# Spacing GpSimd's indirect transfers, first fetches from ScalarE's queue, and second-layer loads, norms and down weights moved forward in a two-layer decoder with routed experts

**Profiler page.** One profiled execution on the slowest core, in us unless ns is written; L12 is line 12 of the kernel. 1 busy time (PEld: TensorE's weight loads), 2 busy tenths in 40 slices (PEclk: granted clock), 3 DMA queues, 4 the chain that ended last, 5 costly groups with the idle time before them and its releaser, 6 DMA issues. The chain is left out here.

```text
span 1444.8 us, 29452 instructions
## 1 busy us (share of the span) xinstructions
PE 1157.7 (80%) x10340; PEld 924.1 (64%) x10341; DVE 489.7 (34%) x1215; ACT 521.8 (36%) x1308; POOL 419.5 (29%) x521
## 2 busy tenths in 40 slices
PE   4988889868695069899947888888763599999998
PEld 2666767756353047676736667676542598989997
DVE  1255543555641012222233444554327300000223
ACT  2324433334131023333315555665430243333342
POOL 2022121121237731477441444121105300020143
PEclk9888988967698579999979999999755899999999
DMA  4011059900433323454440000000017564555573
GB/s 137 16 45 30 16 197 352 341 2 1 177 109 109 113 63 115 120 149 141 131 148 1 17 17 16 2 2 1 1 42 306 184 215 151 180 178 176 165 242 117
DMA packets 106677, 163.44 MB, mean 113 GB/s; under 512 B 16816, under 2 KB 86048, under 8 KB 104864
## 3 DMA queue, kind: packets, MB, share of 16 engines
q1 hardware_dynamic: 83344, 124.41, 26.4%
q0 software_dynamic: 9696, 26.75, 5.8%
q10 hardware_dynamic: 13536, 10.83, 2.3%
HBM read 100.87 MB, written 61.08 MB: 112 GB/s over the span
## 5 line engine op out<-in xcount | busy, mean ns | idle before, releaser
L2220 PE MATMUL bank<-m_XGT,m_w 128*128 128x128 f32 x1248 | 153.6, 283 | 4.4 <-issue 2.2
L2220 PEld LDWEIGHTS bank<-m_XGT,m_w 128*128 128x128 f32 x1248 | 149.2, 199 | 6.1 <-issue 4.5
L2234 PE MATMUL bank<-m_w,m_HT 128*128 x624 | 141.2, 379 | 0.0
L2071 ACT ACTIVATE m_HT<-bank,m_b 128x128 f32<-128x128 f32 x312 | 89.0, 369 | 108.3 <-PE bank L2220 73.2
L2234 PEld LDWEIGHTS bank<-m_w,m_HT 128*128 128x128 f32 x624 | 115.9, 191 | 14.2
L1311 PE MATMUL bank<-m_W,m_XGT 128*128 x316 | 110.8, 474 | 3.7 <-issue 2.8
L1015 POOL DMA_INDIRECT GA<-ys,r_pos x64 | 62.2, 972 | 101.6 <-DVE m_Y L1253 76.3
L2031 POOL DMA_INDIRECT m_GA<-ys,r_pos x32 | 31.6, 989 | 177.2 <-SPq L1989 168.5
L1184 ACT ACTIVATE m_XGT<-bank 128x256 f32<-128x256 f32 x79 | 30.3, 383 | 120.1 <-DVE m_Y L1253 88.4
L1311 PEld LDWEIGHTS bank<-m_W,m_XGT 128*128 128x128 f32 x316 | 55.4, 195 | 23.0 <-issue 6.3
L1133 POOL DMA_INDIRECT xs<-X,r_pos x64 | 62.4, 975 | 25.6 <-issue 15.2
(11 more groups left out here) (345 smaller groups left out, 2398.9 us busy)
## 6 DMA issues: line engine op xcount, KB each, us to landing
m_w<-in_m_w SPq DMA_DIRECT2D x47, 1024.0 KB, 5.4
m_XG<-xs SPq DMA_DIRECT2D x118, 128.0 KB
xs<-zeros SPq DMA_DIRECT2D x1, 10112.0 KB, 33.6
ys<-zeros SPq DMA_DIRECT2D x1, 10112.0 KB, 49.8
ys<-m_Y ACTq DMA_DIRECT2D x79, 128.0 KB
m_W<-in_w SPq DMA_DIRECT2D x2, 2816.0 KB, 14.5
xs<-zeros SPq DMA_DIRECT2D x1, 4992.0 KB, 47.9
ys<-zeros SPq DMA_DIRECT2D x1, 4992.0 KB, 34.2
```

Of the source, the lines that this page charges most:

```text
L2071: last = nc.scalar.activation(HT[:, b % 2, at, :], BU[i][:, c * P:(c + 1) * P], ACT.Gelu, bias=b1[:, b % WB, at:at + 1])
L2220: last = nc.tensor.matmul(BU[i][:, c * P:(c + 1) * P], w1[:, b, m, lo:lo + P], XGT[:, b % 2, m * P:(m + 1) * P], start=m == 0, stop=m == K ...
L2234: last = nc.tensor.matmul(BY[b % 2][:, 0:DIM], HT[:, b % 2, c, :], w2[:, bass.ds(e, 1), c, :], start=c == 0, stop=c == CH - 1)
```

**Timings so far.**

| | before |
|---|---|
| median of 3 runs | 1445.8 us (1440.53 to 1446.75) |
| the profiled execution | 1446.67 us, span 1444.8 us |
| mean granted TensorE clock | 0.875 of full speed |
| TensorE busy | 1157.7 us (80%) |
| VectorE, ScalarE, GpSimd busy | 489.7, 521.8, 419.5 us |
| moved by the DMA engines | 163.44 MB, mean 113 GB/s |

**Reference program.**

```python
x = _layernorm(x + _L0_attn_ref(x, ...))            # linear attention, 16 heads
x = _layernorm(x + _L0_xattn_ref(x, ctx_2048, ...)) # cross attention
x = _layernorm(x + _L0_ffn_ref(x, ...))             # 16 experts of inner width 176, 4 per token, and 2 shared ones
x = _layernorm(x + _L1_attn_ref(x, ...))            # causal attention, 16 heads on 4
x = _layernorm(x + _L1_xattn_ref(x, ctx_2048, ...)) # cross attention, 32 heads
x = _layernorm(x + _L1_ffn_ref(x, ...))             # 8 experts of inner width 1024, 2 per token

# _L0_ffn_ref
h = jax.nn.silu(einsum('td,eid->eti', xt, W1)) * einsum('td,eid->eti', xt, W3)
y = einsum('etd,te->td', einsum('eti,edi->etd', h, W2), combine)
z = (jax.nn.silu(xt @ Ws1.T) * (xt @ Ws3.T)) @ Ws2.T
# _L1_ffn_ref, for each expert e: Ce stands for the tokens that did not choose e
Ye = _gelu(x @ w1[e] + b1[e]) @ w2[e] + b2[e]
Ce = _gelu(b1[e]) @ w2[e] + b2[e]
out = out + active * wgt[..., k:k + 1] * where(mask, Ye, Ce)
```

**Change tried.** In moe0 the addition of Z to X, in quarters of the old operand, is issued between the scatters, and the landing of the tile before is awaited after the second scatter of a tile. The combine's fetches are issued one by one between the additions of the tile before. The table that tells when a token tile's rows are ready is worked out ahead of the last shared products. The first seven tile loads are issued by ScalarE, the other ones by SyncE, which checks `in_place` only for one load in four, and in the later part not at all. SyncE also loads layer1's weights after 48 tiles and its transposed context after 60, and the first four token tiles are normed in moe0's pipeline. The buffers of tiles and results lie in those of the shared experts. The down weights of moe1 are loaded when layer1 begins, into SBUF that moe0 has left; in layer1 the context takes the room of XT, and some buffers lie in it. In moe1 each tile's scatters have to land before the next tile's are issued (LAG 1), ScalarE issues the first four tile loads and the first four w1, two of those behind the transposed copies of the first tiles, and TensorE, like VectorE, waits for the down weights. The diff, cut:

```diff
-    def ready_on_dve(self, nc, dve, ident, req_bank, ready_bank, ahead):
+    def ready_on_dve(self, nc, dve, ident, req_bank, ready_bank, ahead, fill=None, fills=((), ())):
 
 
         do, e, v = self.steps, self.e, nc.vector
@@ -968,17 +968,23 @@
         do(dve, v.tensor_scalar(self.after[:], self.rank[:], 1.0 + ahead, None, ALU.add))
         do(dve, v.tensor_scalar(self.req[:], self.req[:], self.after[:, 0:1], None, ALU.mult))
         self.req_step = do.k
+        for i in fills[0]:
+            fill(i)
         dve.wait_ge(self.counted, 4)
         do(dve, v.tensor_reduce(self.last[0:TILES, :], req_bank[0:TILES, 0:P], AX, ALU.max))
         do(dve, v.tensor_scalar(self.diag[0:TILES, 0:TILES], ident[0:TILES, 0:TILES], self.last[0:TILES, 0:1], None,
                                 ALU.mult))
         self.ready_step = do.k
+        for i in fills[1]:
+            fill(i)
         dve.wait_ge(self.counted, 5)
         v.tensor_copy(self.ready[:], ready_bank[:, 0:TILES]).then_inc(self.placed, 1)
 
-    def ready_on_pe(self, nc, pe, ones, ident, req_bank, ready_bank):
+    def ready_on_pe(self, nc, pe, ones, ident, req_bank, ready_bank, between=None):
         pe.wait_ge(self.steps.sem, self.req_step)
         nc.tensor.transpose(req_bank[0:TILES, 0:P], self.req[:], ident[:]).then_inc(self.counted, 1)
+        if between:
+            between()
...
+def fetch_row(pool, fx, t, k, done):
+
+    pool.indirect_dma_start(
+        out=fx.GA[:, t % 2 * (t < EARLY), k, :], out_offset=None, in_=fx.ys,
+        in_offset=bass.IndirectOffsetOnAxis(ap=fx.pos0[:, t, k:k + 1], axis=0)).then_inc(done, 16)
+
+
+def fetch_rows(pool, fx, t, done):
     for k in range(TOP0):
-        pool.indirect_dma_start(
-            out=fx.GA[:, t % 2, k, :], out_offset=None, in_=fx.ys,
-            in_offset=bass.IndirectOffsetOnAxis(ap=fx.pos0[:, t, k:k + 1], axis=0)).then_inc(done, 16)
-
-
-def add_rows(nc, pool, fx, t, own):
-
-    rows, x = fx.GA[:, t % 2], fx.X[:, t, :]
+        fetch_row(pool, fx, t, k, done)
+
+
+def add_rows(nc, pool, fx, t, own, fetch=None):
+
+    rows, x = fx.GA[:, t % 2 * (t < EARLY)], fx.X[:, t, :]
     for k in range(TOP0):
+        if fetch:
+            fetch(k)
...
+    def load_weights(self, sp, io):
+        for dst, src in ((self.wq, io["sa_wq"]), (self.wk, io["sa_wk"]), (self.wv, io["sa_wv"]), (self.wo, io["sa_wo"]),
+                         (self.xwkv, io["xb_wkv"]), (self.xwq, io["xb_wq"]), (self.rw1, io["rw1"])):
+            sp.dma_start(dst[:], src.rearrange("(m p) o -> p m o", p=P)).then_inc(self.ld_n, 16)
+        sp.dma_start(self.rw2[:], io["rw2"]).then_inc(self.ld_n, 16)
+
+    def load_context(self, sp, io, place):
+        for m in range(KC):
+            sp.dma_start(place[:, m, :], io["cT"][m * P:(m + 1) * P, :]).then_inc(self.ld_c, 16)
+
+    def moments_on_dve(self, nc, dve, X, own):
+        dve.wait_ge(self.whole, 1)
+        for t in range(2 * self.NORMED):
+            last = nc.vector.bn_stats(self.st[:, t, :], X[:, t, :])
+        own(dve, last)
+        for t in range(2 * self.NORMED):
+            last = nc.vector.bn_aggr(self.mv[:, t, :], self.st[:, t, :])
+        last.then_inc(self.stats, 1)
+
+    def root_on_pool(self, nc, pool, neghalf, own):
+        n = 2 * self.NORMED
+        pool.wait_ge(self.stats, 1)
+        own(pool, nc.gpsimd.tensor_scalar(self.rs[:], self.mv[:, :, 1], EPS_LN, None, ALU.add))
+        nc.gpsimd.tensor_tensor(self.rs[:], self.rs[:], neghalf[:, 0:1].broadcast_to([P, n]), ALU.pow).then_inc(self.root, 1)
+
+    def apply_on_dve(self, nc, dve, X):
+        dve.wait_ge(self.root, 1)
+        for t in range(2 * self.NORMED):
+            nc.vector.tensor_scalar(X[:, t, :], X[:, t, :], self.mv[:, t, 0:1], self.rs[:, t:t + 1], ALU.subtract, ALU.mult)
...
-        XG, XGT = sb("XG", [P, 4, DIM]), sb("XGT", [P, 2, KC * P])
+        XG, XGT = GS[:].rearrange("p a (b d) -> p (a b) d", d=DIM), sb("XGT", [P, 2, KC * P])
         SG, H, HT = sb("SG", [P, 2, I0]), sb("H", [P, 2, I0]), sb("HT", [P, 2, 2, P])
-        Y = sb("Y", [P, 2, DIM])
+        Y = US[:, 0, :].rearrange("p (b d) -> p b d", d=DIM)
...
-                def slot(j):
-                    return sp.value_load(r.tslot[0:1, bass.ds(j, 1)], min_val=0, max_val=NT - 1)
-
-                def load(j, b):
-                    need, s = sp.value_load(r.tneed[0:1, bass.ds(j, 1)], min_val=1, max_val=TILES), slot(j)
+                def load(j, b, checked=None):
+                    if checked is not None:
+                        need = sp.value_load(r.tneed[0:1, bass.ds(checked, 1)], min_val=1, max_val=TILES)
+                    s = sp.value_load(r.tslot[0:1, bass.ds(j, 1)], min_val=0, max_val=NT - 1)
                     sp.wait_ge(t_full, j + 1)
-                    sp.wait_ge(in_place, need)
+                    if checked is not None:
+                        sp.wait_ge(in_place, need)
                     sp.dma_start(XG[:, b, :].unsqueeze(1), slots[:, bass.ds(s, 1), :]).then_inc(ld_x[b], 16)
 
-                for j in range(7):
+                def weights():
+                    fx.l1.load_weights(sp, io)
+
+                def context():
+                    sp.wait_ge(sh_full, 2 * SC * GROUPS)
+                    fx.l1.load_context(sp, io, fx.XT)
+
+                load(FIRST, FIRST % 4, FIRST)
+                with sp.Fori(0, CHECKED // 4) as i:
+                    for b in range(4):
+                        load(i * 4 + (FIRST + 1 + b), b, i * 4 + (FIRST + 4) if b == 0 else None)
+                sp.wait_ge(in_place, TILES)
+                done = FIRST + 1 + CHECKED
+                for upto, visit in ((48, weights), (60, context), (NT - (NT - done) % 4, None)):
+                    with sp.Fori(0, (upto - done) // 4) as i:
+                        for b in range(4):
+                            load(i * 4 + (done + b), b)
+                    if visit:
+                        visit()
+                    done = upto
+                for j in range(NT - (NT - FIRST - 1) % 4, NT):
                     load(j, j % 4)
-
-                def step(j, b, ahead):
-                    if follows(ahead, 7):
-                        load(j + 7, (b + 3) % 4)
-
-                tile_pipeline(sp, step, NT)
                 for b in range(2):
                     sp.wait_ge(stored[b], 16 + 16 * ((NT + 1 - b) // 2))
...
+                def add_shared(t, half):
+                    part = fx.X[:, t, half * P:(half + 1) * P]
+                    pool.wait_ge(z_used, t // 2 + 1)
+                    nc.gpsimd.tensor_tensor(part, part, Z[:, t, half * P:(half + 1) * P], ALU.add).then_inc(z_added, 1)
+
                 for t in range(TILES):
                     for k in range(TOP0):
                         pool.indirect_dma_start(
                             out=fx.xs, out_offset=bass.IndirectOffsetOnAxis(ap=r.pos[:, t, k:k + 1], axis=0),
                             in_=fx.X[:, t, :], in_offset=None).then_inc(sent[t % 2], 16)
-                    if t:
-                        landed(t - 1)
+                        if t and k == 1:
+                            landed(t - 1)
+                        if t and k % 2:
+                            add_shared(t - 1, k // 2)
                 landed(TILES - 1)
-                pool.wait_ge(z_used, PAIRS)
-                for p in range(PAIRS):
-                    nc.gpsimd.tensor_tensor(fx.X[:, pair_tiles(p), :], fx.X[:, pair_tiles(p), :], Z[:, pair_tiles(p), :],
-                                            ALU.add).then_inc(z_added, 1)
-                pool.wait_ge(z_added, PAIRS)
+                for half in range(2):
+                    add_shared(TILES - 1, half)
+                pool.wait_ge(z_added, 2 * TILES)
                 own = fx.pool_steps
 
-                def gather(t):
+                def may_fetch(t):
                     pool.wait_ge(y_used, pool.value_load(r.ready[0:1, t:t + 1], min_val=3, max_val=NT + 2))
                     pool.sem_inc(due, 1)
-                    fetch_rows(nc, pool, fx, t, gathered[t % 2])
+
+                def fetch(t, k):
+                    fetch_row(pool, fx, t, k, gathered[t % 2])
 
                 pool.wait_ge(r.placed, 3)
-                gather(0)
+                may_fetch(0)
+                for k in range(TOP0):
+                    fetch(0, k)
                 for t in range(EARLY):
                     if t + 1 < EARLY:
-                        gather(t + 1)
+                        may_fetch(t + 1)
                     pool.wait_ge(gathered[t % 2], 16 * TOP0 * (t // 2 + 1))
-                    add_rows(nc, pool, fx, t, own)
+                    add_rows(nc, pool, fx, t, own, (lambda k: fetch(t + 1, k)) if t + 1 < EARLY else None)
+                    if t == 2 * fx.l1.NORMED - 1:
+                        pool.sem_inc(fx.l1.whole, 1)
+                    if t == 9:
+                        fx.l1.root_on_pool(nc, pool, fx.neghalf, own)
...
+                def load(j, b):
```

(162 more changed lines are left out.)

26 lines of the change are left out of this document (9 added, 17 removed).

**Effect.** Run time went down by 4.7%.

| | before | changed |
|---|---|---|
| median | 1445.15 us (4 runs, 1440.53 to 1446.75) | 1375.61 us (4 runs, 1365.84 to 1381.53) |
| ratio to before | | 0.9526, 95% interval 0.9485 to 0.9568 |
| the profiled execution | 1446.67 us, span 1444.8 us | 1381.53 us, span 1379.7 us |
| mean granted TensorE clock | 0.875 | 0.888 |

The account below looks back on a forecast made before the run. The prediction took TensorE to be held by three stretches of standing still, not its own work, where the change acts. Savings of 45 + 14 + 14 = 73 us gave 1445.8 - 73 = 1373 us, range 1342 to 1418.

Parts of the forecast that it names:

- The hold comes from the unbroken stream: Start of the first expert layer: engines stand still because of GpSimd's unbroken indirect transfers, not bandwidth; TensorE waits 55.2 us.
- The rival, a hold with another cause that lasts as long as the longer scatters: First experts: additions and landing waits lengthen scatters by some 44 us against 14 saved, 1476 us; slower given 0.05.
- The case in which only the other two stretches shrink: Partial release: only the second layer's start and the second experts' start gain, about 1418 us; no separate chance given.
- 45 of TensorE's 55.2 us saved: Start of the first experts: freed engines save some 45 us, as scatters feed tiles faster than TensorE eats them.
- 14 us at the entry to the second layer: Of 18.4 us waiting for the transposed context, 14 go by loading it during the experts, first two pairs already normed.
- 14 us at the second experts: Start of second experts: 14 of 26.7 us (14.3 remote, 12.4 for tiles behind weights in the same queue) saved.

**Why the prediction was right, and which of its steps were not.**

The forecast was 1373 us, and 1375.6 was measured. That the sum came so near is in part luck: in the first experts a start that came earlier than forecast made up for a slowdown that the forecast had put at nothing. The main cause of the gain is that GpSimd's stream of indirect scatters is broken up, in both expert layers. With the additions put back behind the first experts' scatters the kernel took 1409.6 us, 34 more than the changed kernel; with the second experts' scatters unbroken again it took 1399.9, 24 more. The entry to the second layer, with its loads and norms moved forward, gained 13.0 us more. These three, 34 + 24 + 13 = 71, come near the 69.5 us measured, though what it costs to undo parts one by one need not add up: by stages of the profiled runs the first experts gained 39.5, the entry 13.0 and the second experts 19.5, and the second layer lost 6.9.

**The hold comes from the unbroken stream: right.** Before, GpSimd issued a scatter about every 1.27 us from 426.7 to 507.4 us, with the DMA engines 0.30 busy. ScalarE waited 58.3 us in two copies, and VectorE 72.0 us, 54 of them after the transpose that it waited for had ended (462.4 to 516.4 us). The kernel before, with nothing but additions of 0.47 us between the scatters, started its first slot tile at 449.0 us in place of 518.5 and took 1422.0 us; the rest of the change without those additions started it at 523.5. The early start needs neither the new place of the ready table nor the loads from ScalarE: the kernel before with the additions has neither, and with the first seven loads back on SyncE the changed kernel started its first slot tile at 453.9 us and took 1374.4. The rival, a hold with another cause that lasts as long as the longer scatters (1476 us), fell with that. The case in which only the other two stretches shrink (about 1418 us) is close to the change without its additions between the scatters, 1409.6 us.

The stream does not hold the engines from its first scatter on, nor does the hold end with its last. In the kernel before, 13 scatters were issued up to 444 us while TensorE, VectorE and ScalarE went on with the shared experts (busy us: PE, PEld, DVE, ACT, POOL, then PEclk, DMA share, GB/s):

```profile
426.70:444.00 17.30, 17.30 (x59) 10.77 (x59) 8.76 (x24) 4.87 (x9) 13.48 (x13) 1.00 0.26 92
```

And the last scatter, which had landed by 509.8 us, came 8.2 us ahead of ScalarE's next copy:

```profile
507.37 0.96 POOL L1133 DMA_INDIRECT xs<-X,r_pos  x1 [0.30 <-issue]
...
515.58 0.60 ACT L1179 ACTIVATE m_Z<-bank 128x512 f32<-128x512 f32 x1 [25.99 <-remote]
...
516.35 0.28 DVE L972 TENSOR_REDUCE r_last<-bank 16x1 f32<-16x128 f32 x1 [72.00 <-remote]
```

With the additions put back behind the scatters it was 9.7 us (510.1 to 519.8). What starts and ends the hold, no run shows.

**45 of TensorE's 55.2 us saved, as the scatters feed the tiles faster than TensorE eats them: the size came out near, the step behind it failed.** The start came 65.0 us earlier, but the pipeline of the slot tiles took 241.8 us in place of 216.3, so 39.5 us were left. Scattered rows were there in time, as TensorE waited for a load only once, 3.9 us for the first tile; what was slow was the engines between. While scatters last, ScalarE and VectorE get on mostly at the breaks (from 474 to 486 us ScalarE starts anew behind each of five additions in a row), and a tile takes 5.3 us in place of 2.5. The forecast took the hold as gone once the stream had breaks; it is only loosened by them. TensorE's clock made no difference to this pace between two runs with the same stream and loads: it was granted at 0.77 of full speed in the changed kernel and at 0.93 with the down weights loaded late, and a tile took 5.3 us in both. A break behind every scatter brought 4.2 us a tile, with a time of 1372.0 us that cannot be told apart from that of the change. The number of breaks does not set it alone either: with the same additions it was 9.2 us a tile with the first seven loads back on SyncE, and 9.4 in the kernel before with nothing but the additions put between. There the clock was lower too (0.59 and 0.64); why the pace fell, no run shows.

**14 us at the entry to the second layer: right in size.** The gap of TensorE went from 18.8 to 5.8 us, 13.0. What is left is mostly 5.5 us of wait for VectorE's mask. TensorE's wait of 18.4 us for the context, the transposed input of the cross attention, is gone; how much the early norms add to that, no run shows.

**14 us at the second experts, as the down weights leave the queue and the scatters land one tile at a time: the size came out, half of the reason did not.** From the last router product to the first down product it is 13.9 us less, and 5.6 more were gained behind it. But the wait for the first tiles, 12.4 us before, is still 11.7, and with the down weights loaded late again the kernel took 1377.4 us. What gained was the wait for landing, as a break in the stream: with the scatters unbroken again the kernel took 24 us more. The wait makes the scatters last 102 us in place of 41, and no cost of that shows: TensorE takes about 7.6 us for a tile of the second experts (288 us from the first to the last of 39), and behind the first tiles it waits for none. The Trainium skill, "DMA: Bandwidth & Descriptors", "Anatomy of one DMA — SWDGE (gpsimd) path", puts most of such a transfer's fixed 2 us into the receipt of its writes; the trace has waits of that size at some of the breaks, 2.23 to 2.28 us behind a pair of scatters, though not what fills them, while at others GpSimd waits up to 6.8.

What stays open is what the held engines lack. It is neither data nor another engine's word where VectorE, with the second experts' scatters unbroken, stops for 4.46 and 8.64 us between groups of one sum that wait only for its own. It is not the DMA engines' bandwidth, at 0.30 busy. Nor is it signals alone: the range checks by which ScalarE makes ready its loads wait for no signal, and in that run they took 0.67 to 0.70 us in seven of eight cases in place of at most 0.03; SyncE's took about 0.70 us in six of eight cases between 450 and 508 us in the kernel before. The Trainium skill, "SBUF — State Buffer", "SBUF: two separate sides", has one place where engines contend for SBUF, a port pair that VectorE and GpSimd share and that ScalarE never waits for. By that rule VectorE alone could be held; here ScalarE was held for 58.3 us as well, so that port does not account for it. What slows even such steps, be it the supply of instructions or something else, no run here tells.

**What to carry to other kernels.**

Where several engines stand still together for releasers the profile does not name, look at what GpSimd is issuing at that time: an unbroken run of indirect transfers can be the cause, even with DMA engines that are mostly idle. Put useful short work of GpSimd, or a wait for landing that really stops it, between the transfers; that lengthens the stream and still gains, as long as the stream stays ahead of what it feeds. Expect the engines to be slowed, not free, at least until the last transfer is issued, and price the work that now overlaps it at that slower pace.

**What the runs showed of the hardware.**

Indirect transfers issued every 1.27 us held ScalarE for up to 32.3 us between two copies and VectorE for some 54 us, with the DMA engines busy 0.30 of the time. The hold was not there in the first 17 us of the stream, and it outlasted the last transfer by 8.2 us. Checks of a loaded number that wait for no signal were slowed as well, to about 0.70 us in place of some 0.02. An addition of 0.47 us behind every second transfer let the engines go on, mostly at the breaks, at 5.3 us for a slot tile against 2.5 without transfers; one behind every transfer, at 4.2 us. Where SyncE issued the first seven loads, the same additions gave 9.2 us a tile.
